# Transformer tower on one core: expert bias loaded and turned early, x tiles issued behind the spread keys, and the two expert products interleaved round by round

## The diff under test

Three things move. The four loads of the expert bias go ahead of the controller's load; TensorE turns the bias before the attention weights, and VectorE, no longer ScalarE, copies it. Of batch 1's x tiles only the first is loaded where all four were; the other three are issued behind SyncE's two loads of spread keys. TensorE's order of expert products goes from E0 E1 C0 E2 C1 E3 C2 C3 (E the first product of a round, C the two halves of the second) to E0, first half of C0, E1, second half of C0, first half of C1, E2, and so on.

```diff
+XN0 = (5, 4)
@@ SyncE
-            def load_x(b, waits):
-                for t in range(TILES):
+            def load_x(b, waits, tiles=range(TILES)):
+                for t in tiles:
...
                 for g in range(2 if first else 4):
                     sp.dma_start(k_bd[32 * g:32 * g + 32, :, g, PAD:PAD + SEQ], kT[32 * g:32 * g + 32, :, :]).then_inc(k_spread, 16)
-                if not first:
+                if first:
+                    load_x(1, X0[1], range(1, TILES))
+                else:
                     for part in range(2):
                         sp.wait_ge(v_spread[part], 64 * b)
...
+            for q4 in range(4):
+                sp.dma_start(f_bias_sb[q4:SLOTS:4, :].rearrange("g (j f) -> g j f", j=2),
+                             f_bias.rearrange("e s f -> (e s f)").rearrange("(g j q f) -> q g j f", j=2, q=4, g=8)[q4]).then_inc(f_bias_loaded, 16)
             sp.dma_start(ctl_sb[:, :, :], controller.rearrange("(k p) e s -> p k (e s)", p=P)).then_inc(ctl_loaded, 16)
...
-            load_x(1, X0[1])
-            for q4 in range(4):
-                sp.dma_start(f_bias_sb[q4:SLOTS:4, :].rearrange("g (j f) -> g j f", j=2),
-                             f_bias.rearrange("e s f -> (e s f)").rearrange("(g j q f) -> q g j f", j=2, q=4, g=8)[q4]).then_inc(f_bias_loaded, 16)
+            load_x(1, X0[1], (0,))
             spread_kv(0, WIDE0, 4, True)
@@ TensorE
                 first_token_products(t, 2)
+            pe.wait_ge(f_bias_loaded, 64)
+            turn4(0, X0[0] + 4, [f_bias_sb[0:32, :]])
             for n in (1, 0, 2):
                 turn_qkv_weights(n)
...
-                        room(i, X0[i] + 4)
+                        room(i, XN0[i])
...
-            wide_first(2, HIGH0[0] + 5, after(X0, 5), WIDE0)
+            wide_first(2, HIGH0[0] + 5, after(XN0, 1), WIDE0)
...
             for t in range(TILES):
                 value_rows(t, 2, 2)
-            pe.wait_ge(f_bias_loaded, 64)
-            turn4(0, X0[0] + 5, [f_bias_sb[0:32, :]])
             turn_x(1, 0, after(PREP, jobs_in(0)[0]))
             scores(0, WIDE0 + 1, (0, 1, 2))
...
             expand(0)
-            expand(1)
             for rnd in range(4):
                 contract(0, rnd)
+                if rnd < 3:
+                    expand(rnd + 1)
                 contract(1, rnd)
-                if rnd < 2:
-                    expand(rnd + 2)
@@ ScalarE
-                high(i, X0[i] + 4, xnT_high[:, i, :])
+                high(i, XN0[i], xnT_high[:, i, :])
...
-            take(0, X0[0] + 5, f_biasT[:, :], bank[0][:, 0:32])
...
             odd_experts(0)
-            odd_experts(1)
             for n in range(16):
                 take_contracted(act, nc.scalar.copy, n, 0)
-                if n in (3, 7):
-                    odd_experts(n // 4 + 2)
+                if n in (1, 5, 9):
+                    odd_experts(n // 4 + 1)
@@ VectorE
             nc.vector.tensor_tensor(var_eps[:, 3:4], mean_var[:, 3:4, 1], var_eps[:, 3:4], ALU.add).then_inc(eps_added, 1)
+            dve.wait_ge(filled[0], X0[0] + 5)
+            nc.vector.tensor_copy(f_biasT[:, :], bank[0][:, 0:32]).then_inc(copied[0], 1)
             normalise_first(3, rstd_ready)
...
             even_experts(0)
-            even_experts(1)
             for n in range(16):
                 take_contracted(dve, nc.vector.tensor_copy, n, 1)
-                if n in (3, 7):
-                    even_experts(n // 4 + 2)
+                if n in (1, 5, 9):
+                    even_experts(n // 4 + 1)
```

## The program it belongs to

```python
h = einsum('bhid,oi,od->bho', x, weighted_sum, weight)        # x: 4 x 512 x 256 x 4, C = 256
h = h + attn(layernorm(h))   # 2-sided window of 13 keys, 16 heads of 16, relative bias
h = h + ffn(layernorm(h))

def ffn(x):                                    # 32 experts x 4 sets, 32 wide; groups of 32 tokens
    logits = einsum('bgtd,des->bgtes', grouped, controller) + tie
    perm = (logits == max(logits, over t))                    # one token of each group per expert
    dispatched = einsum('bgtd,bgtes->bgesd', grouped, perm)
    inner = relu(einsum('bgesd,desf->bgesf', dispatched, f1) + bias)      # first expert product
    intermediate = einsum('bgesf,esfd->bgesd', inner, f2)                 # second expert product
    return einsum('bgesd,bgtes->bgtd', intermediate, perm)
```

## The kernel as it stood

| | |
|---|---|
| time, median of 3 runs | 256.41 us (254.56 to 258.27) |
| time of the profiled execution, its span | 256.52 us, 254.6 us |
| busy: TensorE, weight load, VectorE, ScalarE, GpSimd | 93%, 81%, 68%, 47%, 23% |
| granted TensorE clock, mean | 0.993 |
| chain that ended last | 73% TensorE, 9% SyncE's queue, 6% VectorE, 4% DMA |
| issue of the 18 loads into `tab_scratch` | 4.86 to 18.39 us |
| issue of `ctl_sb`, next on SyncE | 18.43 us |
| issue of batch 1's four x tiles (512 KB each) | 23.61 us, 1.85 us |
| turn of the attention weights begins on TensorE | 23.51 us |
| issue of the four `k_bd` loads on two queues | 31.39 us; 3.1 to 5.7 us to landing |
| last value product of batch 0 ends, first scores begin | 36.30, 38.66 us |
| second turn of an x tile of batch 1, first use of the values | 42.29, 57.48 us |
| second product, one round (64 pairs of weight load and matmul) | 3.84 us |
| all expert products | 198.13 to 225.14 us |

### Profiler output for the unedited kernel

The page is one execution under the profiler, slowest core; times in us unless marked ns, Lnnn a source line. Parts: engine busy times, 40 slices in busy tenths (PEclk is TensorE's granted clock), DMA queues, the critical chain, the costliest instruction groups (busy, mean ns, idle before and its releaser), DMA issues.

```text
span 254.6 us, 8017 instructions
## 1 busy us (share of the span) xinstructions
PE 236.4 (93%) x3352; PEld 206.0 (81%) x3352; DVE 174.0 (68%) x395; ACT 120.7 (47%) x237; POOL 58.1 (23%) x66
## 2 busy tenths in 40 slices
PE   7899889999999999999999999979876979889995
PEld 7899679998888998888799889858665879876662
DVE  3646725787857777966788785797975366666773
ACT  5553644355451455634245546174576244553331
POOL 8802401223611112540113361153200000000000
PEclk9999999999999999999999999999999799999999
DMA  6933968830049822015900595754996000002222
GB/s 200 355 49 90 314 186 155 233 130 3 0 102 186 198 100 82 4 23 153 158 1 3 214 399 138 170 80 109 215 214 129 5 3 5 3 3 82 85 82 86
DMA packets 36153, 30.20 MB, mean 119 GB/s; under 512 B 21542, under 2 KB 32022, under 8 KB 36118
## 3 DMA queue, kind: packets, MB, share of 16 engines
q1 hardware_dynamic: 32822, 28.90, 44.4%
q10 hardware_dynamic: 3296, 0.79, 1.6%
HBM read 23.28 MB, written 4.35 MB: 109 GB/s over the span
## 4 chain that ended last, share of the span: by engine, by line
PE 73%; SPq 9%; DVE 6%; DMA 4%; issue 4%; ACT 1%; POOL 0%; DVEq 0%
PE bank L386 23%; PE bank L376 19%; PE bank L723 6%; SPq L321 5%; PE bank L485 5%; PE bank L467 4%; PE bank L704 4%; PE bank L752 4%; DMA f_bias_sb<-L_ffn_bias 4%; PE bank L651 3%; PE bank L499 2%; SPq L274 1%; PE bank L521 1%; PE bank L526 1%; PE bank L523 1%
## 5 line engine op out<-in xcount | busy, mean ns | idle before, releaser
L1371 POOL TENSOR_TENSOR score<-score,row_max 128x512 f32<-128x512 f32 x16 | 16.8, 1049 | 70.7 <-DVE row_max L1073 70.7
L1019 DVE TENSOR_TENSOR xT_low<-bank,xT_high 128x512 fp32r<-128x512 f32 x32 | 20.6, 686 | 17.2 <-ACT xT_high L794 17.0
L794 ACT CAST xT_high<-bank 128x512 fp32r<-128x512 f32 x32 | 17.4, 595 | 18.7 <-PE bank L376 18.7
L815 ACT COPY h<-bank 128x256 f32<-128x256 f32 x16 | 6.0, 373 | 25.0 <-DVE stat L1029 25.0
L376 PE MATMUL bank<-ident,x_sb 128*128 128x128 f32 x128 | 17.0, 275 | 0.5 <-ACT f_biasT L790 0.4
L1330 DVE COPY mixed<-bank 128x512 f32<-128x512 f32 x16 | 11.1, 692 | 8.4 <-PE bank L376 8.4
L790 ACT COPY mixed<-bank 128x512 f32<-128x512 f32 x16 | 9.4, 586 | 15.4 <-PE bank L376 15.4
L376 PE MATMUL bank<-ident,interT_a 128*128 128x128 f32 x64 | 15.6, 285 | 0.9 <-DVE interT_b L772 0.9
L467 PE MATMUL bank<-k_bd,q_eo 128*32 128x128 f32 x512 | 15.6, 274 | 0.0
L376 PEld LDWEIGHTS bank<-ident,x_sb 128*128 128x128 f32 x128 | 14.1, 141 | 1.8 <-issue 1.6
L723 PE MATMUL bank<-inner_bd,f_sb 64*128 64x128 f32 x256 | 15.1, 274 | 0.0
(11 more groups left out here) (159 smaller groups left out, 591.7 us busy)
## 6 DMA issues: line engine op xcount, KB each, us to landing
x_sb<-x SPq DMA_DIRECT2D x16, 512.0 KB, 5.7
f_sb<-L_ffn_f SPq DMA_DIRECT2D x32, 128.0 KB, 4.4
v_bd<-v_scratch SPq DMA_DIRECT2D x16, 136.0 KB, 4.3
v_scratch<-v_sb SPq DMA_DIRECT2D x8, 256.0 KB, 2.2
f_early<-L_ffn_f SPq DMA_DIRECT2D x4, 512.0 KB, 5.4
out<-y_sb SPq DMA_DIRECT2D x16, 128.0 KB, 1.7
k_bd<-kT SPq DMA_DIRECT2D x14, 128.0 KB, 2.6
v_bd<-v_scratch SPq DMA_DIRECT2D x14, 120.0 KB, 3.1
```

The costliest lines, as they stand in the source:

```text
L794: nc.scalar.copy(dst, bank[i][:, :]).then_inc(high_done[i] if done is None else done, 1)
L1019: nc.vector.tensor_tensor(dst, bank[i][:, :], high_part.bitcast(F32), ALU.subtract).then_inc(copied[i], 1)
L1371: nc.gpsimd.tensor_tensor(rows, rows, row_max[:, t, :].unsqueeze(2).broadcast_to([P, 16, KEYS]), ALU.subtract).then_inc(shifted, 1)
```

## On the chip

Run time went up by 0.71%.

The changed kernel takes 257.83 us (median of 20 runs, 256.92 to 260.23) against 256.14 us of the kernel before (20 runs). The ratio is 1.0071, with a 95% interval of 1.0049 to 1.0092: 1.8 us slower. The profiled executions are 257.06 us after and 256.52 us before, spans 255.3 and 254.6 us, so these two traces show less than half of the difference. The mean granted clock is 0.993 in both, and for the changed kernel that is one of its better runs: 16 of the 20 have 0.977 to 0.987.

A forecast was written before the change was run, and what follows sets the result against it. The prediction took TensorE, busy for 93% of the span, to bound the kernel where the change acts. From 256.4 us it took 1.2 us for the start and 0.4 us for the experts: 254.8 us, range 253.0 to 257.2 us.

The forecast's parts named there:

- The earlier bias and x turn gain 1.2 us: Start: TensorE no longer waits for the bias, its turn and ScalarE's copy; 1.4 us less 0.15 us for the turn.
- TensorE must now wait 2.0 us for bias and ReLU of round 0: Experts: the second product of round 0 directly follows the first and waits until 203.38 us, no longer covered by round 1.
- 2.3 us of stalls (1.53 us in round 1, 0.75 us in round 3) are regained: Experts: stalls read as instruction supply falling behind in dense short matmuls should mostly go when spread between slower products.
- 2.0 us paid against 2.3 us regained, so the experts gain 0.2 to 0.5 us: Experts: wait paid against stalls regained, some 0.1 us lost in later rounds; 0.4 us entered the sum.
- The strongest way to the other side: Bias lands 1.5 us late and holds up all behind; stalls return beside the exposed 2.0 us: 258.8 us; slower: 0.04.

The follow-up runs named there:

- round 1 ahead: The changed kernel with the first product of round 1 ahead of the second product of round 0 again: 255.94 us, ratio 0.9997.

## Afterwards

### Why the prediction was wrong

The forecast was 1.6 us faster, 254.8 us with a range of 253.0 to 257.2 us. The kernel became 1.8 us slower, 257.83 us, outside the range and on the other side.

**The main cause** is that the new order of the expert products leaves TensorE idle for 1.75 us between the first product of round 0 and the second, while VectorE and ScalarE do bias and ReLU, and that in most traces (three of four with such a wait) the clock is at half behind that idle time, in a product that TensorE's own matmul rate paces. The order of products alone made the kernel 2.3 us slower (ratio 1.0088, 1.0051 to 1.0126). The kernel before with such a wait alone added, in its old order, became 3.5 us slower (1.0135, 1.0078 to 1.0192). With two matmuls that nobody reads put into the wait, the changed kernel went from a ratio of 1.0071 to 0.9989: 2.1 us gained although the second product started no earlier behind bias and ReLU. The mean granted clock was below 0.99 in 23 of 31 runs of the changed kernel, in 4 of 46 of the kernel before, in 2 of 12 with the wait filled and in 5 of 6 with the wait alone. In the changed kernel's trace the 32 matmuls behind the wait take 3.46 us at a granted clock of 0.50; in another trace of the same kernel, at 1.00, they take 2.06 us. So the low clock costs 1.4 us there, and 3.68 - 2.06 = 1.6 us in the trace of the order alone. Whole runs agree: the two of the changed kernel with a mean clock of 1.000 took 256.12 and 256.30 us, 1.5 to 1.7 us less than its median, against 255.98 us (median of 25) for the kernel before at that clock.

**A smaller part is at the very end.** The trace of the changed kernel at full clock begins its last output copy at 250.66 us, 1.3 us ahead of the 251.94 us of before, nearly the gain that was forecast. Its span is 0.1 us shorter all the same. The last stores take longer to land. Issues of stores from 248 us on, KB each, median us from issue to landing; first the trace before, then the one of the changed kernel at full clock:

```profile
out<-y_sb SPq DMA_DIRECT2D x4, 128.0 KB, 1.8
out<-y_sb SPq DMA_DIRECT2D x3, 128.0 KB, 2.9
```

From the end of the last output copy to the end of the span it is 2.2 us in the kernel before, with the start alone, with the wait alone and with the wait filled, and 2.6, 2.7, 2.9 and 3.4 us in the other four traces, all with interleaved rounds. In those four the last 16 KB packet of the instruction queue moves beside the last store (251.59 to 252.47 us in the trace with 3.4 us, 248.91 to 250.24 us in that of before), and the last store lands 0.9 to 1.1 us behind it. That the packet holds up the store is a reading and was not tested. The wait filled moved this packet too, so 0.4 to 1.2 us of its 2.1 us may be this end and not the clock.

Point by point:

- **The earlier bias and x turn gain 1.2 us: right.** With the start changed alone the kernel took 255.44 us, ratio 0.9964, 0.9 us faster, with 0.2 to 1.6 us in the interval; at a mean clock of 1.000 it was 1.3 us. The bias landed in time at its new place, the spread keys were there, no x tile came late. The traces show why it can come out smaller: the trace before happened to begin its first x turn at 7.26 us, the seven others at 7.46 to 7.96 us. The old start reaches batch 1's x turn at 37.67 to 37.74 us whatever its beginning, as the bias load pins it there; the new one carries a late beginning along. I had read the gain from a trace with an early beginning.
- **TensorE must now wait 2.0 us for bias and ReLU of round 0: right in size.** It was 1.75 us.
- **2.3 us of stalls (1.53 us in round 1, 0.75 us in round 3) are regained: mostly right.** The stall of 1.53 us in round 1 went away whole. Of the 0.75 us in round 3 some 0.3 us was left (2.24 us for 128 matmuls against 1.92 us), and 0.2 us appeared in the second product before it (4.07 against 3.85 us). So 1.7 us, and not 2.3 us.
- **2.0 us paid against 2.3 us regained, so the experts gain 0.2 to 0.5 us: the step that failed.** (The terms give 0.2 us, the sum took 0.4 us.) The sum set an idle wait against idle stalls as if idle time had only its length. At full clock that nearly holds: from the bias of round 0 to the mixing stage the changed kernel takes 24.30 us at full clock, and 24.08 us where round 1 is computed ahead, also at full clock. The term left out is the clock behind the wait. With it the same stretch took 25.46 and 26.13 us: 1.3 and 2.0 us over the 24.13 us of before. The end behind the experts, 0.4 to 1.2 us longer, was not in the sum either.
- **The strongest way to the other side** was named as a late bias and returning stalls, 258.8 us. The time came out near that, but neither happened to an extent that counts, so the nearness is luck. It had no low clock in it.

**Why the half clock was free before.** The trace before shows the granted clock at 0.50 too, from 198.0 to 200.2 us, in the first product of round 0. It costs little there, and my reading is that instruction supply sets the pace in that stretch. From the last stall in the dispatch to the start of the bias, round 0 takes 4.48 us in the trace before and 4.62 us in the one with the start alone, both at half clock like the filled wait with 4.48 us, and 4.33 to 4.60 us in the four traces that have it at full clock (the changed kernel's two, round 1 ahead, order alone): what the clock gives back becomes stall. Stalls with nothing to wait for come once in 128 matmuls with their 128 weight loads, behind the 117th matmul of round 0 and the 116th of round 1. The 27 packets of one instruction queue hold 0.44 MB, 16 KB each; in the trace before, three of them are through at 199.84, 203.73 and 216.06 us, and three stalls end at 201.42, 204.97 and 217.30 us, 1.2 to 1.6 us later. When TensorE waited 1.64 us ahead of round 1, the stall in it shrank from 1.53 to 0.25 us. This fits supply that catches up; no run changed the supply itself. The Trainium skill, "Runtime: NRT & Kernel Launch", section on instruction fetch mechanics, says that instructions come in 16 KiB blocks of 256; by that rule, the trace agrees in the spacing. The second product is paced by the array (3.84 us for 64 matmuls, no stall), so a low clock there is paid in full: 1.4 us for about 3 us of it.

**The clock itself.** The rows show two levels, 0.50 and 1.00. The Trainium skill, "TensorE: Matmul & The Clock Gate", Part 1, puts it so: "the default state is throttled, and activity releases the throttle"; the traces agree in that the low stretches in the expert rounds set in during or just behind idle time of TensorE. In the changed kernel's first trace it had stood for 0.41, 0.95 and 1.75 us between 198.03 and 202.53 us, and the clock fell; in the second it had stood for 0.41, 0.95 and 1.76 us, and the clock stayed at 1.00. With the 1.75 us filled it was 1.00 behind.

**What stays open.** What decides whether the clock falls behind the wait is not known: three of the four traces with the wait have it there, none of the four without. Three of those four (before, start alone, wait filled) have a half-clock stretch in round 0 instead, where it costs little. The mean clock of a run does not say where its low stretches lie. In the first 20 runs of the changed kernel, four with a mean clock of 0.993 took 256.92 to 257.95 us, and four with 0.977 and 0.978 took 258.45 to 260.23 us; its two traces, at 0.993 and 1.000, are thus among its faster runs, which fits with its median lying 1.7 us above while their spans are 0.7 us above and 0.1 us below the span of before. How the cost divides between the low clock and the late last store is an estimate from single traces and two full-clock runs. Whether interleaving rounds 2 and 3 alone gains or costs anything isn't resolved (0.9997 with, 0.9964 without, intervals 0.9971 to 1.0023 and 0.9936 to 0.9992).

### What to carry to other kernels

Before you take away the work that covers an engine's turnaround, price the wait and also what the array does behind it: in most traces an uncovered wait of 1.75 us was paid twice, once as idle time and once as a product that took 3.46 us for 2.06. Ask what limits each stretch: a low clock or a wait is free where another limit, here, by my reading, the supply of instructions, already holds TensorE back, and is paid in full where the array sets the pace. And where a load pins a point of the schedule, read the gain from the beginnings of several runs, as one early beginning makes it too large. Last, look at several runs' clocks before you explain a difference by one trace: the two traces here were faster than most runs of their kernel.

### What the runs showed of the hardware

- Two float32 matmuls of 512 columns into a bank that was free at that time, placed in an idle wait, made the whole kernel 2.1 us faster (ratio 1.0071 to 0.9989).
- The low clock can last far longer than the idle time ahead of it: with a wait of 1.64 us added to the old order, the clock was 0.50 from 202.5 to 208 us, over 128 matmuls of the first product and some of the second, its expert rounds took 3.1 us longer (27.21 against 24.13 us), and the whole kernel 3.5 us, twice the wait.
- Where rounds 0 and 1 of the first product ran back to back, dense matmuls of 64 columns (128 in 1.99 us) stalled once in 128 matmuls and 128 weight loads, and went on 3.5 to 4.1 us after the time before, with the DMA share at 0.04 or less: 1.53 us of stall in the trace before, 2.08 us in the one with the start alone. These stalls ended 1.2 to 1.6 us behind a 16 KB packet of the instruction queue.
- Idle times of 0.41, 0.95 and 1.75 us on TensorE, one behind the other in round 0, were followed by half clock in one trace of the changed kernel, and the same idle times by full clock in another.
